# A two-layer recurrence swept in parallel chunks: x loaded in three parts, layer 0 two steps ahead of layer 1, and another order of the opening

### What is the reference?

```python
# layer 0: over 512 steps
xw = einsum('ntd,dh->nth', x, Wx) + b
h = tanh(xw[t] + h @ Wh)              # h starts from cond
z = x + h
# layer 1: over 512 steps
gate = sigmoid(h1 @ Wh1.T + z[t] @ Wz.T + b1)
h1 = tanh(h1 * (1 - alpha) + gate * z[t])   # h1 starts from cond
out = z + h1
```

### What does the change do?

x comes in three loads rather than four: parts 0:2 and 2:5 on ScalarE's queue, and 5:8 on SyncE's queue, behind wh and ahead of w1z. TensorE multiplies step 7 of x behind the first recurrent product of layer 0 rather than ahead of it. Layer 0 runs 2 steps ahead of layer 1 instead of 3, which makes the opening's loop one pass shorter. In that loop ScalarE seeds layer 0's sums one step earlier, opens the gate before it makes layer 1's tanh, and `gate` has two buffers; the squares of the early states follow behind the loop, and VectorE multiplies their slopes in by step 5 rather than by step 6. In a full step VectorE makes `leaked` ahead of z. The comparison at the end takes the greatest absolute difference with a reduction, rather than squares and a count of them.

```diff
-LAG = 3
+LAG = 2
-BEGUN = FULL + 2
+BEGUN = FULL + LAG - 1
-        gate = sb("gate", [P, NC, CHUNKS])
+        gate = sb("gate", [P, 2, NC, CHUNKS])
...
         def _(sp):
             sp.dma_start(wx_sb[:, :, :], wx).then_inc(wx_loaded, DMA_INC)
             sp.dma_start(wh_sb[:, :, :], wh).then_inc(wh_loaded, DMA_INC)
+            sp.dma_start(x_part(x_sb, 5, 8), x_part(x, 5, 8)).then_inc(x_loaded[2], DMA_INC)
             sp.dma_start(w1z_sb[:, :, :], w1z).then_inc(w1z_loaded, DMA_INC)
...
             multiply_x(5)
             multiply_x(6)
-            pe.wait_ge(x_loaded[7], DMA_INC)
-            multiply_x(7)
             pe.wait_ge(wh_loaded, DMA_INC)
             pe.wait_ge(xw_ready, 1)
             recur0(-2, 0)
-            pe.wait_ge(x_loaded[0], DMA_INC)
+            pe.wait_ge(x_loaded[7], DMA_INC)
+            multiply_x(7)
             multiply_x(0, 2)
...
             pe.wait_ge(h0_fed, BEGUN + 1)
             recur0(BEGUN)
+            pe.wait_ge(z_ready, FULL + 2)
+            multiply_z(FULL, alone=True)
             pe.wait_ge(w1h_loaded, DMA_INC)
...
+            def early_tanh1(u):
+                for c in range(NC):
+                    act.wait_ge(mixed_ready, gates(u - 1) + c + 1)
+                    if u == -1:
+                        tanh = nc.scalar.activation(early1[0][:, c, 1:CHUNKS], mixed[:, c, 0:CHUNKS - 1], ACT.Tanh)
+                    else:
+                        tanh = nc.scalar.activation(state1(u)[:, c, :], mixed[:, c, 0:CHUNKS], ACT.Tanh)
+                    tanh.then_inc(h1_ready if u == FULL - 1 else h1_known, 1)
...
             act.dma_start(x_part(x_sb, 0, 2), x_part(x, 0, 2)).then_inc(x_loaded[5], DMA_INC)
-            act.dma_start(x_part(x_sb, 2, 3), x_part(x, 2, 3)).then_inc(x_loaded[7], DMA_INC)
-            act.dma_start(x_part(x_sb, 3, 5), x_part(x, 3, 5)).then_inc(x_loaded[0], DMA_INC)
-            act.dma_start(x_part(x_sb, 5, 8), x_part(x, 5, 8)).then_inc(x_loaded[2], DMA_INC)
+            act.dma_start(x_part(x_sb, 2, 5), x_part(x, 2, 5)).then_inc(x_loaded[7], DMA_INC)
...
             step0_halves(-1, sum0(-1))
+            act.wait_ge(h0_fed, 1)
+            seed0(1)
             for t in range(BEGUN):
-                act.wait_ge(summed0, NC * (t + AHEAD - 1) + 1)
-                if t < 4:
-                    act.wait_ge(xw_ready, 4 + (t + 1) // 2)
-                seed0(t + 1)
                 step0(t, NC * (t + AHEAD)).then_inc(h0_fed, 1)
+                if t < BEGUN - 1:
+                    act.wait_ge(h0_fed, t + 2)
+                    if t < 3:
+                        act.wait_ge(xw_ready, 5 + t // 2)
+                    seed0(t + 2)
+                for c in range(NC):
+                    act.wait_ge(summed_z, NC * t + c + 1)
+                    open_gate(t - 1, c, biased=True)
                 if t >= 1:
...
-                if t <= FULL:
-                    for c in range(NC):
-                        act.wait_ge(summed_z, NC * t + c + 1)
-                        open_gate(t - 1, c, biased=True)
-                if t >= FULL:
-                    square(t - FULL - 1)
-                if t == FULL:
-                    act.wait_ge(bias1_spread, 1)
-                    act.wait_ge(gate_ready, gates(FULL - 1))
-                    seed1(FULL + 1)
+                    early_tanh1(t - 2)
+            act.wait_ge(bias1_spread, 1)
+            act.wait_ge(gate_ready, gates(FULL - 1))
+            seed1(FULL + 1)
             step0(BEGUN, NC * (BEGUN + AHEAD)).then_inc(h0_known, 1)
             seed0(BEGUN + 1).then_inc(h0_fed, 1)
+            early_tanh1(FULL - 1)
+            square(-1)
+            square(0)
             act.wait_ge(h1_ready, states1(FULL - 1))
             square(FULL - 1)
...
-                if FULL - 1 <= u < 2 * FULL - 1:
-                    add_slope(u - FULL + 1).then_inc(early_slopes, 1)
-                    if u >= FULL:
-                        dve.wait_ge(early_slopes, u - FULL + 2)
-                if FULL <= u < LAST and j < STEPS - 1:
-                    slope = add_slope(u)
-                    if j == STEPS - 2:
-                        slope.then_inc(slope_steps, 1)
-                        slope_starts(u + 1)
-                if u < LAST and j == STEPS - 1:
-                    next_starts1(u)
-                if u >= FULL - 1 and u < STEPS1 - 1:
+                if u == FULL - 1:
+                    dve.wait_ge(h1_ready, states1(u))
+                    multiply_leak(u + 1)
+                    dve.wait_ge(h0_known, known0(u + 2))
+                    add_z(u + 2)
+                    add_slope(0).then_inc(early_slopes, 1)
+                    dve.wait_ge(early_slopes, 1)
+                    add_slope(1).then_inc(early_slopes, 1)
+                elif u >= FULL and u < STEPS1 - 1:
+                    if u < FULL + 2:
                         dve.wait_ge(early_slopes, u - FULL + 2)
+                        add_slope(u - FULL + 2).then_inc(early_slopes, 1)
+                        dve.wait_ge(early_slopes, u - FULL + 3)
+                    if u < LAST and j == STEPS - 2:
+                        add_slope(u).then_inc(slope_steps, 1)
                         slope_starts(u + 1)
+                    elif u < LAST and j < STEPS - 1:
+                        add_slope(u)
+                    if u < LAST and j == STEPS - 1:
+                        next_starts1(u)
+                    else:
+                        dve.wait_ge(h1_ready, states1(u))
+                        multiply_leak(u + 1)
                     if u >= LAST:
                         dve.wait_ge(z_kept, j + 1)
-                    if u + 2 < BEGUN:
-                        dve.wait_ge(h0_fed, u + 4)
-                    else:
-                        dve.wait_ge(h0_known, known0(u + 2))
+                    dve.wait_ge(h0_known, known0(u + 2))
                     add_z(u + 2)
+                    if u < LAST and j == STEPS - 2:
+                        finish_slope_starts(u + 1)
+                    if j == STEPS - 1:
+                        dve.wait_ge(h1_ready, states1(u))
+                        multiply_leak(u + 1)
...
-                    if j == STEPS - 1:
-                        dve.wait_ge(h1_ready, states1(u))
-                    else:
-                        dve.wait_ge(h0_known, known0(u + LAG))
-                    multiply_leak(u + 1)
-                    if j == STEPS - 2 and u < LAST:
-                        finish_slope_starts(u + 1)
...
+            def find_farthest(layer):
+                dve.wait_ge(checked, 2 * layer + 1)
+                nc.vector.tensor_reduce(farthest[:, layer:layer + 1], apart[:, layer], mybir.AxisListType.XY, ALU.max, apply_absolute_value=True).then_inc(checked, 1)
             def count_small(layer):
                 dve.wait_ge(checked, 2 * layer + 2)
-                nc.vector.tensor_scalar(agreeing[:, layer], squared_apart[:, layer], AGREE * AGREE, 0.0, ALU.is_le, ALU.add, accum_out=agreed[:, layer:layer + 1])\
-                    .then_inc(compared, 1)
+                nc.vector.tensor_scalar(agreed[:, layer:layer + 1], farthest[:, layer:layer + 1], AGREE, 1.0, ALU.is_le, ALU.mult).then_inc(compared, 1)
...
-                    if u == STEPS1 - 2:
-                        square_difference(0)
...
+            find_farthest(0)
             count_small(0)
             dve.wait_ge(h1_last, NC * SWEEPS)
             difference(1)
...
-            square_difference(1)
+            find_farthest(1)
             count_small(1)
```

More of the change, by code:

```diff
@@ L89, in two_recurrences @@
         apart = sb("apart", [P, 2, NC, CHUNKS - 1])
-        squared_apart = sb("squared_apart", [P, 2, NC, CHUNKS - 1])
-        agreeing = sb("agreeing", [P, 2, NC, CHUNKS - 1])
+        farthest = sb("farthest", [P, 2])
         agreed = sb("agreed", [P, 2])
@@ L127, in x_part @@
             return tile[:, VECTORS * (begin > 0) + begin * NC * CHUNKS:VECTORS + end * NC * CHUNKS]
-        x_loaded = {first: sem(f"x{first}_loaded") for first in (5, 7, 0, 2)}
+        x_loaded = {first: sem(f"x{first}_loaded") for first in (5, 7, 2)}
         wx_loaded = sem("wx_loaded")
@@ L357, in open_gate @@
                 if biased:
-                    opened = nc.scalar.activation(gate[:, c, :], sums, ACT.Sigmoid, bias=bias1_cols[:, c:c + 1])
+                    opened = nc.scalar.activation(gate[:, u % 2, c, :], sums, ACT.Sigmoid, bias=bias1_cols[:, c:c + 1])
                 else:
-                    opened = nc.scalar.activation(gate[:, c, :], sums, ACT.Sigmoid)
+                    opened = nc.scalar.activation(gate[:, u % 2, c, :], sums, ACT.Sigmoid)
                 opened.then_inc(gate_ready, 1)
@@ L385, in _ @@
             step0_halves(-1, sum0(-1))
+            act.wait_ge(h0_fed, 1)
+            seed0(1)
             for t in range(BEGUN):
-                act.wait_ge(summed0, NC * (t + AHEAD - 1) + 1)
-                if t < 4:
-                    act.wait_ge(xw_ready, 4 + (t + 1) // 2)
-                seed0(t + 1)
```

(64 more changed lines are left out.)

### What did one profiled run look like?

How to read it: one execution, slowest core, us unless ns; L and a number is a source line. 1 busy time by engine, 2 the same in 40 slices (tenths; PEclk the granted TensorE clock), 3 DMA queues, 4 the chain that set the end, 5 groups by cost and what they waited for, 6 DMA issues and landing times.

```text
span 87.5 us, 4920 instructions; the slowest of 8 cores (86.8 to 87.5 us)
## 1 busy us (share of the span) xinstructions
PE 75.7 (87%) x2076; PEld 67.8 (78%) x2076; DVE 62.4 (71%) x335; ACT 64.9 (74%) x341; POOL 0.3 (0%) x5
## 2 busy tenths in 40 slices
PE   4894899979995999999699999699999969999951
PEld 2393879868894998899689998699889968998840
DVE  1012146785999878779888688977877988878981
ACT  0622068998997698998689989879899868788850
POOL 1000000000000000000000000000000000000000
PEclk9999999999999999999999999999999999999999
DMA  2996200000000000000000000000000000021011
GB/s 35 259 180 164 91 0 0 7 0 15 0 7 0 0 7 0 7 0 7 0 11 4 7 0 7 0 0 7 0 7 0 7 0 11 0 71 60 7 63 57
DMA packets 1894, 2.41 MB, mean 28 GB/s; under 512 B 208, under 2 KB 1360, under 8 KB 1872
## 3 DMA queue, kind: packets, MB, share of 16 engines
q1 hardware_dynamic: 1296, 1.57, 6.7%
q10 hardware_dynamic: 576, 0.53, 2.8%
HBM read 1.58 MB, written 0.52 MB: 24 GB/s over the span
## 4 chain that ended last, share of the span: by engine, by line
ACT 36%; DVE 34%; PE 13%; DMA 8%; issue 4%; ACTq 1%
DVE gated L475 15%; PE acc L215 12%; ACT h L429 10%; DMA x_sb<-x_dram 8%; DVE mixed L480 7%; ACT gate L360 7%; ACT squares L368 5%; ACT acc L333 5%; ACT h L339 5%; DVE slopes L497 2%; DVE moves L526 2%; ACT gate L358 2%; DVE partly L512 1%; DVE leaked L500 1%; PE mixed L215 1%
## 5 line engine op out<-in xcount | busy, mean ns | idle before, releaser
L215 PE MATMUL acc<-h,wh_sb 128*64 128x64 f32 x720 | 29.5, 224 | 0.9 <-ACT h L339 0.6
L215 PE MATMUL acc<-h,w1h_sb 128*64 128x64 f32 x576 | 24.6, 228 | 4.9 <-DVE h L529 3.2
L215 PEld LDWEIGHTS acc<-h,w1h_sb 128*64 128x64 f32 x576 | 19.7, 137 | 9.6 <-ACT h L429 5.3
L215 PE MATMUL acc<-z,w1z_sb 128*64 128x64 f32 x672 | 27.0, 223 | 0.0
L215 PEld LDWEIGHTS acc<-h,wh_sb 128*64 128x64 f32 x720 | 24.8, 138 | 1.8 <-ACT h L339 1.1
L215 PEld LDWEIGHTS acc<-z,w1z_sb 128*64 128x64 f32 x672 | 23.2, 138 | 0.2
L475 DVE TENSOR_TENSOR gated<-gate,z 128x64 f32<-128x64 f32 x80 | 14.8, 222 | 9.7 <-ACT gate L360 8.2
L333 ACT ACTIVATE acc<-xw 128x128 f32<-128x128 f32 x44 | 12.6, 286 | 3.6 <-PE acc L215 3.6
L360 ACT ACTIVATE gate<-acc 128x64 f32<-128x64 f32 x70 | 11.9, 223 | 4.0 <-PE acc L215 3.9
L429 ACT ACTIVATE h<-mixed 128x64 f32<-128x64 f32 x62 | 11.1, 224 | 3.9
L480 DVE TENSOR_TENSOR mixed<-leaked,gated 128x64 f32<-128x64 f32 x72 | 13.0, 226 | 0.0
(11 more groups left out here) (54 smaller groups left out, 38.5 us busy)
## 6 DMA issues: line engine op xcount, KB each, us to landing
out_dram<-out_cols SPq DMA_DIRECT2D x3, 128.0 KB, 2.1
wx_sb<-wx_dram SPq DMA_DIRECT2D x1, 256.0 KB, 3.2
wh_sb<-wh_dram SPq DMA_DIRECT2D x1, 256.0 KB, 4.6
w1z_sb<-w1z_dram SPq DMA_DIRECT2D x1, 256.0 KB, 7.2
w1h_sb<-w1h_dram SPq DMA_DIRECT2D x1, 256.0 KB, 8.0
x_sb<-x_dram ACTq DMA_DIRECT2D x1, 192.0 KB, 8.1
x_sb<-x_dram ACTq DMA_DIRECT2D x1, 132.0 KB, 3.4
x_sb<-x_dram ACTq DMA_DIRECT2D x1, 128.0 KB, 7.4
```

The source lines that it names most:

```text
L215: last = nc.tensor.matmul(out[TILE * j:TILE * (j + 1)], w[:, c, o * P + TILE * j:o * P + TILE * (j + 1)], rows, start=start, stop=False, s ...
```

### What were the times without the change?

| what | value |
|---|---|
| time, median of 3 runs (lowest, highest) | 89.82 us (89.68, 89.84) |
| profiled execution: own time | 89.32 us |
| its span, first to last instruction, slowest core | 87.5 us |
| busy share of the span | PE 87%, ACT 74%, DVE 71%, PE weight load 78% |
| granted TensorE clock | 1.000 on the slowest core; 0.995 to 1.000 on all |
| chain that ended last, by engine | ACT 36%, DVE 34%, PE 13%, DMA 8%, issue 4%, ACTq 1% |
| loads on the SyncE queue, in this order: issue to landing | wx 3.2, wh 4.6, w1z 7.2, w1h 8.0 us, 256 KB each |
| loads on the ScalarE queue: issue to landing | x 0:2, 132 KB, 3.4 us; x 3:5, 128 KB, 7.4 us; x 5:8, 192 KB, 8.1 us |

### Faster or slower?

Change in run time: -1.1%.

The changed kernel takes 88.41 us (median; 88.19 to 89.04) against 89.75 us for the kernel before: 1.34 us less. The recorded ratio is 0.9887 with a 95% interval of 0.9845 to 0.9928, which is 0.65 to 1.39 us less; the ratio of the two medians, 0.985, lies in that interval. The forecast was 87.8 us, between 86.9 and 88.9 us. Some executions of a kernel fall into a slower state (of the kernel before 3 of 20 beside the first four experiments and 1 of 7 beside the fifth, of the new loads alone 1 of 10); every median and ratio here leaves them out.

A forecast was written before the change was run, and what follows sets the result against it. The opening was taken to wait for data, then TensorE's own work, with the full steps' loop unchanged. Gains of 1.2 + 0.6 + 0.3 - 0.1 = 2.0 us from 89.8 gave 87.8 us, between 86.9 and 88.9.

The forecast's parts named there:

- 1.2 us for the new loads of x: Opening: without TensorE's wait for x, the product of steps 0 and 1 starts near 7.9 us, not 9.13; 1.2 us gained.
- the rest, for which 0.8 us had been forecast: Terms besides the loads: shorter opening 0.6 us, step 6's slope 0.3, full steps nothing, the end 0.1 lost.
- the products ahead of 6.5 us: Opening: TensorE's work before xw of step 6 is ready at 6.5 us, when the first recurrent product starts.
- the load of wh, which the forecast had at 6.5: Opening: wh and x's steps 0 and 1, paired on ScalarE's queue, both land at an estimated 6.5 us.
- the opening behind its loop's start, 0.6 us forecast: Up to the first full step: gate first, one layer 0 step less, squares behind the loop; 0.6 us gained.
- ScalarE's own work, 1.24 us, as the floor: Opening's loop: gate first breaks the 1.32 us return of layer 1's tanh; ScalarE's work, about 1.24 us, remains.
- the full steps neither gain nor lose: 36 full steps: the loop stays; VectorE's 0.30 us idle for the gate fits swapped `leaked` and z; zero change.
- the one slope less in step 6: Step 6: VectorE loses an early slope, 0.3 us gained.
- The feared loss: Full steps: z waiting for layer 0's tanh costs 0.07 us in 36 steps, 2.5 us, giving 90.3; chance of slower 0.07.
- The end, for which 0.1 us lost had been forecast: End: first layer's reduction moves behind the last step, second layer's comparison is shorter; 0.1 us lost.

The follow-up runs named there:

- the first four experiments: Changed kernel with old x loads, 88.21 us; kernel before with new loads alone, 89.54; four more idle products in changed kernel, 87.15, and in kernel before, 89.03.
- the fifth: Changed kernel with the old x loads and step 7's product as before, plus four more idle products, on another chip: 87.53 us, ratio 0.9777.

### Why was the prediction right, with two of its terms wrong?

The change made the kernel faster, by 1.34 us where 2.0 had been forecast; the time, 88.41 us, lies in the stated range of 86.9 to 88.9. That it does is in part luck: of the sum, 1.2 us for the new loads of x brought nothing, and the rest, for which 0.8 us had been forecast, brought 1.4.

**The main cause of the gain is the shorter opening and the steps behind it, not the loads.** With the loads of x and the place of step 7's product put back, the changed kernel still took 88.21 us, 1.40 us below the kernel before (89.61 us beside it). With the loads alone, the kernel before took 89.54 us, no clear difference.

**The step that failed: "the product of steps 0 and 1 starts near 7.9 us instead of 9.13", 1.2 us on the path that sets the end.** It was worked out from one core, the slowest of the trace before, whose first data came early (at 4.1 us) and whose products had reached the full rate by the time it mattered. The change took away the wait for x, and behind it stood TensorE's own work, whose rate differs from core to core in the first 9 to 12 us. On the slowest core of the traced execution after the change that product began at 9.26 us and took 1.71 us instead of 0.88. The old wait had kept all cores together (the opening's loop was reached between 10.97 and 11.75 us); without it they spread from 9.83 to 12.85, and the slowest of eight counts. The spread is there in every execution, not only the traced one: the spans of the cores lay 2.3 to 3.1 us apart in the four runs of the changed kernel, and 1.2 to 1.6 us with the old loads put back. With four idle products more, which keep TensorE at work until about the time the first data land, they lay 0.8 to 1.2 us apart, and the changed kernel took 87.15 us instead of 88.41: 1.1 to 1.3 us came back on the slowest core.

That half rate was also the forecast's blind spot in the trace before: the first product there took 0.91 us from start to start on the slowest core (4.19 to 5.10 us), later ones of the same size about 0.5. The forecast did price the products ahead of 6.5 us by their slow rows, but assumed the full rate behind. The Trainium skill, page "TensorE: Matmul & The Clock Gate", section "Part 1: The HAM clock gate", says that the array runs at 1.2 GHz until it has been busy for a while and at 2.4 GHz afterwards, and that the moment varies from run to run. The ratio of the start-to-start times (0.91 to 0.51 and 1.71 to 0.88 us) and the cure by idle products agree with that. The granted clock does not show it: it stands at 1.00, the level of 2.4 GHz, in the same stretches. So that it is the clock which halves is likely, but not shown by a clock row. Loads that get in the way of the matmuls do not explain it: on the slowest core the half rate lasted beyond 10 us, where the DMA engines were busy for 3% of the time.

Behind the four idle products the new loads are worth 0.38 us (87.53 us with the old ones, 87.15 with the new), not 1.2. What the loads would be worth with every product at full rate, no run shows: the idle products themselves hold TensorE until 5.1 us (on core 0 that is 0.9 us after its first data had landed, at 4.1), and on the slowest cores the next two products still run at half rate. There the first recurrent product begins at 7.49 us, and not at 6.5 as forecast, because xw of step 6, which it needs, is ready at 7.38; the load of wh, which the forecast had at 6.5, landed at 7.0.

**Mis-sized the other way: the opening behind its loop's start, 0.6 us forecast.** From the loop's first recurrent product to layer 1's second one the two traces differ by 1.11 us: 0.94 to layer 1's first one and 0.17 to its second. The mechanisms that the forecast named are there: ScalarE opens the gate ahead of its tanh, so that layer 1's tanh returns every 1.15 us instead of 1.32 (the forecast took ScalarE's own work, 1.24 us, as the floor), and layer 0's lead of two steps instead of three saves a pass of the loop. No run separates them. In the trace most of the 0.94 lies in the last stretch of the opening, where the pass and a square are gone: from layer 0's recurrent product for step 5 to layer 1's first product it was 2.24 us before (18.04 to 20.28) and is 1.48 after (19.06 to 20.54).

**Right: the full steps neither gain nor lose, and the one slope less in step 6 is worth 0.3 us.** The steps last 1.69 us as before, and VectorE still idles 0.26 us for the gate. From the end of `mixed` in step 6 to the next `gated` it is 1.14 us, before 1.45. The feared loss, z held up by layer 0's tanh in each step, shows in one step of the last sweep alone, where a comparison and a copy follow z: 1.92 us instead of 1.69. The end, for which 0.1 us lost had been forecast, lost 0.03: from layer 1's last tanh to the end of the span it is 3.42 us (83.88 to 87.30), before 3.39. What the forecast did not have is 0.07 us gained at each of the four sweep ends (2.28 us from one `gated` to the next instead of 2.35); no run shows which part of the edit brought it. Together these make 0.33 us, and the traces differ by 0.29 from layer 1's second recurrent product to the end.

What stays open: why the full rate comes at another time on each core. In the same execution, two cores with nearly the same idle time before their first product (1.25 and 1.34 us) ran it at half and at full rate.

### What carries over to other kernels?

A wait that all cores share may hide work whose length varies from core to core; before pricing its removal, look at what stands behind it on every core, not only on the slowest one, and compare start-to-start times of products of one size. Where the slowest core counts, the worst of eight cores sets the sum. A few idle products that run until about the landing of the first data were worth about as much here (1.1 to 1.3 us) as the whole change (1.34 us).

### What did the runs show of the hardware?

The same product of 16 matmuls took 0.91 us from start to start on some cores and 0.51 on others in the first 12 us, with a granted clock of 1.00 on both. One core that ran at the full rate kept it through a wait of 1.62 us for wh (core 4 of the changed kernel). The first load of x, 132 KB on every core, landed 3.3 to 4.4 us after its issue, depending on the core.
